# One masked b2 product for a pair of tiles, sign and decay in one operation, and setup tiles laid into later buffers

### What does this kernel compute?

```python
k = jax.nn.sigmoid(x @ wk); f = 1.0 - k
sign_f = jnp.sign(f4 - 0.5)                       # the phase of the scan
theta = jnp.cumsum(sign_f, axis=1) * PI
...
h = jnp.einsum('ebsd,edh->ebsh', xm, W1) + b1[:, None, None, :]
h = jax.nn.relu(h)
y = jnp.einsum('ebsh,ehd->ebsd', h, W2) + b2[:, None, None, :]
out = jnp.sum(y * jnp.moveaxis(scores, -1, 0)[..., None], axis=0)
```

### Which lines change?

The 0/1 column no longer stands in the stationary operand. VectorE multiplies `b2_parts` by the column beforehand, once for the eight fixed experts (`own_b2`) and once per chunk for its other tiles (`b2rows`, a new step), and TensorE multiplies 24 rows of ones with the masked rows of both tiles of a pair at once, or, for the eighth group, of one expert repeated over its four tiles. This product now opens the accumulation instead of closing each tile's. `decays` makes the signed decay in one operation in place of two. The tiles `wmod_sb` and `mod_*` of the setup lie in `part_both` and `back`, which are used late. `ORDER` is rewritten from its fourth line on; its new lines are not shown.

```diff
-        own_pick = sb("own_pick", [PARTS, E], BF16)
-        shared_pick = sb("shared_pick", [PARTS, 2, SHARED], BF16)
+        own_pick, own_b2 = sb("own_pick", [PARTS, E], BF16), sb("own_b2", [PARTS, E, D], BF16)
+        shared_pick, shared_b2 = sb("shared_pick", [PARTS, SHARED], BF16), sb("shared_b2", [PARTS, 2, SHARED, D], BF16)
...
+                dve.wait_ge(setup_dve, DVE_SETUP["b2_parts"])
+                dve.tensor_tensor(own_b2[:], b2_parts[:].unsqueeze(1).to_broadcast([PARTS, E, D]),
+                                  own_pick[:].unsqueeze(2).to_broadcast([PARTS, E, D]), ALU.mult).then_inc(setup_dve, 1)
...
                 elif step == "decays":
                     dve.wait_ge(f_ready, n + 1)
-                    dve.tensor_scalar(sgn[:], f[:, p], 0.5, 2.0, ALU.is_equal, ALU.mult).then_inc(sgn_ready, 1)
-                    dve.wait_ge(sgn_ready, n + 1)
-                    dve.scalar_tensor_tensor(decay[p][0][:], sgn[:], 1.0, f[:, p], ALU.subtract, ALU.mult).then_inc(a_ready, 1)
+                    dve.scalar_tensor_tensor(decay[p][0][:], f[:, p], 0.5, f[:, p], ALU.is_equal, ALU.subtract).then_inc(a_ready, 1)
...
+                elif step == "b2rows":
+                    count = TILES[n] - E
+                    dve.wait_ge(pick_made, n + 1)
                     if n >= 2:
                         dve.wait_ge(down_done, FIRST_DUO[n - 1])
+                    dve.tensor_tensor(shared_b2[:, n % 2, 0:count], b2_parts[:].unsqueeze(1).to_broadcast([PARTS, count, D]),
+                                      shared_pick[:, 0:count].unsqueeze(2).to_broadcast([PARTS, count, D]),
+                                      ALU.mult).then_inc(shared_b2_made, 1)
...
                 elif step == "down":
-                    pe.wait_ge(hid_ready, n + 1)
...
                     wait(pe, evicted, n)
+                    mm(MD[:, 0:size(n) * P], all_ones[0:PARTS], b2_rows.rearrange("p k d -> p (k d)"), stop=False)
+                    pe.wait_ge(hid_ready, n + 1)
                     for k in range(size(n)):
                         o, w = MD[:, k * P:(k + 1) * P], weights(n, k)
                         for j in range(HH):
-                            mm(o, hid[:, p, k, j], w[:, (HH + j) * P:(HH + j + 1) * P], start=j == 0, stop=False)
...
-                        last = mm(o, rows.to_broadcast([PARTS, P]), b2_parts[:], start=False)
+                            last = mm(o, hid[:, p, k, j], w[:, (HH + j) * P:(HH + j + 1) * P], start=False,
+                                      stop=k == size(n) - 1 and j == HH - 1)
...
                 elif step == "alldown":
...
+                    mm((L0, L1)[p][:].rearrange("p (c d) -> p c d", c=NT), all_ones[0:PARTS],
+                       own_b2[:, n:n + 1].to_broadcast([PARTS, NT, D]), stop=False)
+                    pe.wait_ge(all_hid_ready, HH * (n + 1))
                     for t in range(NT):
                         o = (L0, L1)[p][:, t * D:(t + 1) * D]
                         for j in range(HH):
...
-                        last = mm(o, own_pick[:, n:n + 1].to_broadcast([PARTS, P]), b2_parts[:], start=False)
```

More of the change, by code:

```diff
@@ L42 @@
[L42 to L85, removed]
-relu.28 scatter.6.3 tr.30 evict.27 wload.31 up.29 xT.30 store.27 down.28 gather.1.3 relu.29 tr.31 evict.28 up.30 xT.31
@@ L87 @@
-store.28 gather.2.0 down.29 relu.30 load.32 load.33 level.7.7 load.34 evict.29 up.31 load.35 gather.2.1 carry.7.7
-store.29 copy.7.3 part.1 down.30 relu.31 tr.32 both.1 gather.2.2 level.7.8 load.36 level.7.9 xT.32 carry.7.8 evict.30
-up.32 carry.7.9 store.30 copy.7.4 gather.2.3 final.1 tr.33 relu.32 down.31 load.37 xT.33 level.7.10 outstore.1
-evict.31 up.33 carry.7.10 store.31 tr.34 relu.33 down.32 load.38 xT.34 level.7.11 wload.36 evict.32 up.34 part.2
-carry.7.11 gather.3.0 copy.7.5 store.32 level.7.12 relu.34 level.7.13 carry.7.12 tr.35 carry.7.13 level.7.14 load.39
@@ L92 @@
-xT.35 down.33 gather.3.1 carry.7.14 copy6.7 both.2 level.7.15 evict.33 wload.37 up.35 copy7.7 carry.7.15 final.2
-gather.3.2 cross.7 store.33 relu.35 tr.36 down.34 load.40 ct.7 outstore.2 xT.36 mix.7 gather.3.3 evict.34 wload.38
-store.34 up.36 og.7 gather.4.0 stats2.7 tr.37 relu.36 down.35 load.41 xT.37 turn2.7 wload.39 evict.35 up.37 rstd.7.1
-onT.7 store.35 part.3 tr.38 down.36 load.42 wog.7 relu.37 both.3 gather.4.1 wload.40 out.7 xT.38 final.3 evict.36
-up.38 store.36 gather.4.2 tr.39 x2.7 relu.38 down.37 load.43 outstore.3 stats3.7 xT.39 wload.41 evict.37 up.39
@@ L97 @@
-gather.4.3 store.37 tr.40 relu.39 down.38 rstd.7.2 xT.40 wload.42 evict.38 up.40 store.38 tr.41 h2.7 relu.40 down.39
-xT.41 turn3.7 wload.43 evict.39 up.41 h2T.7 store.39 part.4 tr.42 down.40 relu.41 both.4 allup.0 xT.42 final.4
-evict.40 store.40 up.42 allrelu.0 outstore.4 down.41 relu.42 tr.43 allup.1 xT.43 evict.41 store.41 up.43 allrelu.1
-down.42 relu.43 alldown.0 evict.42 store.42 down.43 allup.2 evict.43 store.43 logits.7 allrelu.2 alldown.1 choose.7
-gather.5.0 score.7 allup.3 weights.0 gather.5.1 add.0 allrelu.3 add.1 alldown.2 gather.5.2 allup.4 add.2 gather.5.3
@@ L102 @@
-alldown.3 allrelu.4 gather.6.0 allup.5 add.3 gather.6.1 part.5 alldown.4 allrelu.5 both.5 gather.6.2 final.5 allup.6
-gather.6.3 add.4 outstore.5 alldown.5 allrelu.6 allup.7 add.5 part.6 alldown.6 allrelu.7 both.6 final.6 alldown.7
-add.6 outstore.6 add.7 allfinal.0 outstore.7
+level.0.8 qsig.1 level.0.9 carry.0.8 vg.1.0 carry.0.9 qraw.1 level.0.10 vgc.1.0 copy.0.4 level.0.11 carry.0.10 vg.1.1
+decays.1 level.0.12 vgc.1.1 carry.0.11 copy.0.5 level.0.13 carry.0.12 carry.0.13 copy6.0 level.0.14 carry.0.14
@@ new lines @@
+level.0.15 copy7.0 carry.0.15 stats1.2 cross.0 level0.1 ct.0 rstd.2.0 level.1.2 copy0.1 level.1.3 carry.1.2 mix.0
+carry.1.3 norm1.2 level.1.4 level.1.5 copy.1.1 turn1.2 carry.1.4 carry.1.5 hT.2 level.1.6 copy.1.2 level.1.7 carry.1.6
+keys.2 og.0 carry.1.7 queries.2 kf.2 stats2.0 level.1.8 qsig.2 level.1.9 copy.1.3 turn2.0 rstd.0.1 carry.1.8 vg.2.0
+carry.1.9 onT.0 qraw.2 level.1.10 wog.0 vgc.2.0 copy.1.4 level.1.11 carry.1.10 decays.2 out.0 level.1.12 vg.2.1
+carry.1.11 copy.1.5 level.1.13 carry.1.12 vgc.2.1 carry.1.13 level.1.14 copy6.1 carry.1.14 level.1.15 copy7.1
@@ new lines @@
+carry.1.15 x2.0 cross.1 level0.2 ct.1 stats3.0 xload.4 level.2.2 level.2.3 stats1.3 rstd.0.2 copy0.2 rstd.3.0 h2.0
+carry.2.2 turn3.0 norm1.3 level.2.4 h2T.0 carry.2.3 logits.0 copy.2.1 turn1.3 choose.0 level.2.5 hT.3 carry.2.4
+score.0 rank.0 carry.2.5 mix.1 copy.2.2 place.0 table.0 level.2.6 level.2.7 keys.3 queries.3 kf.3 carry.2.6
+scatter.0.0 numbers.0 og.1 level.2.8 qsig.3 carry.2.7 turn2.1 stats2.1 level.2.9 onT.1 vg.3.0 scatter.0.1 copy.2.3
+carry.2.8 vgc.3.0 carry.2.9 level.2.10 copy.2.4 level.2.11 carry.2.10 rstd.1.1 qraw.3 level.2.12 carry.2.11 vg.3.1
@@ new lines @@
+copy.2.5 wog.1 decays.3 level.2.13 vgc.3.1 scatter.0.2 out.1 copy6.2 carry.2.12 carry.2.13 level.2.14 x2.1 level.2.15
+scatter.0.3 copy7.2 carry.2.14 xload.5 carry.2.15 stats3.1 cross.2 ct.2 level0.3 level.3.2 stats1.4 rstd.1.2 level.3.3
+load.0 copy0.3 load.1 rstd.4.0 load.2 h2.1 load.3 carry.3.2 turn3.1 norm1.4 level.3.4 h2T.1 carry.3.3 logits.1
+copy.3.1 turn1.4 choose.1 level.3.5 hT.4 carry.3.4 score.1 rank.1 carry.3.5 mix.2 place.1 copy.3.2 level.3.6 og.2
+level.3.7 stats2.2 keys.4 queries.4 kf.4 carry.3.6 rstd.2.1 carry.3.7 level.3.8 copy.3.3 qsig.4 level.3.9 carry.3.8
@@ new lines @@
+turn2.2 wog.2 carry.3.9 level.3.10 copy.3.4 onT.2 level.3.11 carry.3.10 out.2 qraw.4 carry.3.11 level.3.12 copy.3.5
+level.3.13 decays.4 vg.4.0 copy6.3 vg.4.1 vgc.4.0 carry.3.12 carry.3.13 level.3.14 x2.2 vgc.4.1 level.3.15 tr.0
+copy7.3 load.4 xT.0 carry.3.14 xload.6 carry.3.15 up.0 stats3.2 cross.3 relu.0 tr.1 load.5 ct.3 down.0 xT.1 stats1.5
+rstd.2.2 level0.4 evict.0 wload.4 b2rows.0 rstd.5.0 level.4.2 store.0 level.4.3 up.1 h2.2 tr.2 relu.1 load.6 copy0.4
+turn3.2 xT.2 norm1.5 up.2 h2T.2 carry.4.2 logits.2 relu.2 carry.4.3 copy.4.1 level.4.4 turn1.5 choose.2 level.4.5 hT.5
@@ new lines @@
+tr.3 down.1 load.7 xT.3 carry.4.4 score.2 carry.4.5 rank.2 evict.1 wload.5 copy.4.2 level.4.6 level.4.7 place.2
+store.1 keys.5 carry.4.6 carry.4.7 mix.3 copy.4.3 kf.5 table.1 level.4.8 level.4.9 queries.5 og.3 scatter.1.0
+numbers.1 vg.5.0 qsig.5 stats2.3 turn2.3 vgc.5.0 up.3 carry.4.8 onT.3 carry.4.9 rstd.3.1 copy.4.4 level.4.10 relu.3
+qraw.5 level.4.11 tr.4 carry.4.10 wog.3 vg.5.1 carry.4.11 xT.4 copy.4.5 scatter.1.1 level.4.12 decays.5 vgc.5.1
+level.4.13 out.3 copy6.4 carry.4.12 down.2 scatter.1.2 carry.4.13 x2.3 level.4.14 evict.2 wload.6 level.4.15 up.4
@@ new lines @@
+carry.4.14 copy7.4 carry.4.15 scatter.1.3 store.2 stats3.3 cross.4 relu.4 xload.7 tr.5 down.3 ct.4 xT.5 level0.5
+scatter.2.0 evict.3 wload.7 stats1.6 level.5.2 store.3 level.5.3 copy0.5 up.5 rstd.3.2 carry.5.2 carry.5.3 level.5.4
+relu.5 copy.5.1 level.5.5 rstd.6.0 tr.6 h2.3 down.4 xT.6 scatter.2.1 norm1.6 turn3.3 evict.4 up.6 h2T.3 store.4
```

(95 more changed lines are left out.)

31 lines of the change are left out of this document (6 added, 25 removed).

### What did one profiled run look like?

The page is one execution under the profiler, slowest core; times in us unless marked ns, Lnnn a source line. Parts: engine busy times, 40 slices in busy tenths (PEclk is TensorE's granted clock), DMA queues, the critical chain, the costliest instruction groups (busy, mean ns, idle before and its releaser), DMA issues. The chain is left out here.

```text
span 350.3 us, 6890 instructions
## 1 busy us (share of the span) xinstructions
PE 312.5 (89%) x2039; PEld 257.8 (74%) x2039; DVE 218.3 (62%) x912; ACT 149.1 (43%) x438; POOL 154.0 (44%) x199
## 2 busy tenths in 40 slices
PE   4677888878899999989899999995999999999994
PEld 2355766765698898888799887894788887676662
...
GB/s 209 95 409 364 221 0 31 7 33 116 0 15 122 99 107 122 69 90 69 114 196 90 274 174 102 97 203 187 251 197 181 236 277 265 103 24 53 75 24 60
DMA packets 47860, 46.97 MB, mean 134 GB/s; under 512 B 5096, under 2 KB 37712, under 8 KB 47312
## 3 DMA queue, kind: packets, MB, share of 16 engines
...
q10 hardware_dynamic: 144, 0.39, 0.4%
...
HBM read 32.07 MB, written 14.45 MB: 133 GB/s over the span
## 5 line engine op out<-in xcount | busy, mean ns | idle before, releaser
L465 POOL DMA_INDIRECT back<-rows_out,row_idx x56 | 54.4, 971 | 48.4 <-issue 34.6
L882 PE MATMUL L<-qk 128*128 128x64 f32 (+3 forms) x420 | 59.3, 281 | 6.1 <-DVE qk L693 4.8
L455 POOL DMA_INDIRECT rows_in<-h,row_idx x56 | 55.4, 989 | 20.7 <-issue 15.5
L882 PEld LDWEIGHTS L<-qk 128*128 128x128 f32 (+2 forms) x420 | 53.8, 196 | 12.5 <-DVE qk L693 7.3
L693 DVE TENSOR_TENSOR qk<-qk,decay 128x256 f32<-128x256 f32 x96 | 39.6, 437 | 36.1 <-PE L L882 35.8
L431 POOL TENSOR_TENSOR var_eps<-mean_var,eps 128x4 f32<-128x4 f32 x24 | 5.9, 248 | 108.0 <-DVE mean_var L638 107.8
L882 PE MATMUL MD<-wbuf,hid 128*128 128x128 f32 x208 | 36.3, 300 | 2.0 <-ACT ysb L547 2.0
L541 ACT ACTIVATE hid<-MU,wbuf 128x128 f32<-128x128 f32 x104 | 29.9, 369 | 19.0 <-PE MU L882 19.0
L882 PE MATMUL MU<-xT,wbuf 128*128 128x128 f32 x208 | 29.9, 287 | 3.2 <-issue 2.7
L882 PEld LDWEIGHTS MD<-wbuf,hid 128*128 128x128 f32 x208 | 28.9, 201 | 4.1 <-issue 2.3
L882 PEld LDWEIGHTS MU<-xT,wbuf 128*128 128x128 f32 x208 | 26.8, 198 | 5.6 <-issue 4.5
...
## 6 DMA issues: line engine op xcount, KB each, us to landing
...
```

The source lines that it names most:

```text
L455: pool.indirect_dma_start(out=rows_in[chunk % 2], out_offset=bass.IndirectOffsetOnAxis(ap=row_idx[:, n, i, k:k + 1], axis=0), in_=h2[:, n ...
L465: pool.indirect_dma_start(out=back[:, n % 2, i, k], out_offset=None, in_=rows_out[chunk], in_offset=bass.IndirectOffsetOnAxis(ap=row_idx[: ...
L882: return pe.matmul(o, lhsT, rhs, start=start, stop=stop)
```

### How fast was the old version?

| what | value |
|---|---|
| median of 3 executions | 352.91 us (351.89 to 357.09) |
| the profiled execution: time, span | 352.05 us, 350.3 us |
| mean granted TensorE clock, as a share of full speed | 0.921 |
| TensorE matmuls, busy | 312.5 us (89%), 2039 instructions |
| VectorE, busy | 218.3 us (62%), 912 instructions |
| ScalarE, busy | 149.1 us (43%) |
| GpSimd, busy | 154.0 us (44%) |

### Did it help?

The edit saved 3.1% of the run time.

The changed kernel takes 340.88 us (median of 4 executions, 339.49 to 342.47) against 352.40 us for the kernel before (median of 4, 350.85 to 357.09): a ratio of 0.9689, 95% interval 0.9623 to 0.9754, 11.0 us by the ratio. Some executions of one kernel fall in a slower state, as the one of 357.09 us, and the ratios leave them out. The profiled execution's span went from 350.3 to 340.7 us.

What follows compares the result with a forecast made beforehand. TensorE was taken to bound the kernel where the change acts. From 352.9 us, less 7.3 for the dense group and 9 for the pairs, plus 1 for VectorE, came 337.6; predicted 337 us, range 327 to 348.

Steps and rivals of the forecast that it cites:

- A small b2 product costs TensorE 0.36 us, far more than its 128 columns: Dense down product on TensorE: a tile repeats every 0.80 us, its float32 records alone take 0.44, so b2 costs about 0.36.
- 7.3 us in the dense group, all on the path: Dense group: merging four b2 products into one saves 0.75 to 1.08 us per expert, times eight about 7.3 us, all on the path.
- 12 us of TensorE's time in the pairs, of which 9 reach the end: 40 full pairs: merging two b2 products saves 0.25 to 0.36 us each, about 12 us; three quarters, 9 us, reach the end.
- VectorE's new rows cost 1 us, being mostly in slack: VectorE: new products of 1024 and up to 1920 elements add about 10 us, mostly in slack; 1 us charged.
- The new order counts as zero: Rewritten order of work across the kernel: counted as zero in the forecast time.
- The feared fall of the granted clock over another 40 us stretch: New order leaves TensorE gaps, another 40 us stretch at clock 0.66, 20 us longer, ending near 357; chance of slower 0.08.

### Why was the prediction right, and where it was too high?

The main cause of the measured gain is the merged b2 product. With the small products put back, and the new order, the single sign operation and the moved setup tiles kept, the kernel took 351.12 us, a ratio of 0.9966 (0.9925 to 1.0008) to the kernel before; with all of the change it takes 340.88 us, a ratio of 0.9689 (0.9623 to 0.9754). The prediction said 337 us in a range of 327 to 348, and faster for this reason; direction, cause and range held, and the gain came out at 11.0 us by the ratio instead of about 15. What failed is how much of TensorE's saving reaches the end: of the terms for the eighth group (7.3 us) and for the pairs (9 us), about 4.4 us and 5 to 7 us did.

- *A small b2 product costs TensorE 0.36 us, far more than its 128 columns.* Right. An expert's period in the dense group went from 4.91 to 4.02 us, 0.89 us less, within the forecast 0.75 to 1.08 us. TensorE's busy time fell from 312.5 to 292.9 us. Of the 0.36 us, 0.1 us is the change from float32 to the bf16 product and 0.1 us the change back: the first pair of float32 records behind a b2 product holds the place 0.32 us, the others 0.22. The Trainium skill, page "TensorE: Matmul & The Clock Gate", section "Back-to-back issue gap", puts a stream of 128-column matmuls at about 81 ns each. By that the merging would save an estimated 2.6 us over the 32 small products of the dense group, at most; the trace does not agree for such a product among float32 ones, where one cost 0.36 us, and the measurement decides.
- *7.3 us in the dense group, all on the path.* The size on TensorE was right (8 times 0.89 us, 7.1 us), "all on the path" was not: with the dense group's small products alone put back the kernel took 346.14 us, so they are worth 5.1 us by the ratios, and 4.4 us by the stretch from the start of the last eviction of a pair to the end (38.7 us before, 34.3 in the changed kernel). The gathers for the last two routed groups, 16 operations 1.26 us apart and a last landing of 2.57 us, had been hidden: before, the steps behind them ended at 340.7 us and TensorE's last product at 345.1, 4.4 us later. Less than the saving, so they became the end of the chain. ScalarE and VectorE take that group's last steps ahead of the last expert's, and TensorE stood idle 1.47 us for a relu. With those steps moved behind the last expert's relu, the hole was gone and that stretch was 33.5 us.
- *12 us of TensorE's time in the pairs, of which 9 reach the end.* Less did: 4.7 us by the ratios of the kernel with all small products put back and the kernel with only the eighth group's put back, with some 4 us to either side by the intervals, and 6.9 us by the time from the first to the last eviction of a pair (199.7 us with all small products put back, 192.8 in the changed kernel), of which a part is a higher granted clock. So this term too was probably too large, by 2 to 4 us, which the runs do not fix. In steady stretches behind the attention a pair's period fell by 0.05 us at most, from 2.66 to 2.71 us down to 2.66: the loop of up product, relu, copy of the next pair's rows and next up product took over. With the loop opened by putting that copy ahead of the relu, the period was 2.45 us with the merged products and 2.66 us with the small ones, so the saving was there. It was about 0.2 us, below the 0.25 to 0.36 us of the forecast; over 40 pairs that is an estimated 8 us of TensorE's time, not 12. Even that kernel took 340.26 us: then ScalarE waited 4.87 us for a gather and TensorE 2.56 us behind it. In the changed kernel a like wait for a gather left TensorE idle 3.79 us at 282 us, and from 282 to 288 us it ran at a granted clock of 0.50. That gathers hold this stretch is read from the waits; no run took them away.
- *VectorE's new rows cost 1 us, being mostly in slack.* The rows made per chunk cost nothing that shows: with 6 of the 8.6 us left out (7.4 us cut to 1.1) the kernel took 340.86 us. The rows of the fixed experts, 1.2 us made once at 27 us, were not left out; behind them, the second group's decays came 0.7 to 1.4 us later than in kernels without them that had the same list of steps and the same granted clock there (0.83 or 0.91). So 1 us is about what the traces show at that place, and whether it reaches the end stays open. The estimate of about 10 us of work was fair (8.6 us).
- *The new order counts as zero.* With the old order the kernel took 342.8 us, a ratio of 0.9753 (0.9661 to 0.9846): up to a few microseconds in its favour, 0 within the intervals. The feared fall of the granted clock over another 40 us stretch did not come: from 60 to 100 us it went from 0.66 to 0.75, from 100 to 140 us from 1.00 to 0.99. A small form of it came later: from 260 to 300 us the clock fell from 1.00 to 0.91, with the 6 us at 0.50 behind the hole of 3.79 us.

Open stays the single operation for sign and decay. With two operations again the kernel took 346.03 us, a ratio of 0.9808 (0.9699 to 0.9916), which is more than the 3.4 us of the operation itself and cannot be told from nothing by the intervals. It does not add up with the others either, since order, sign and setup together are worth 1.2 us (1 less 0.9966, of 352.4) where the small products are in place.
